# Attention's weighted sums as four 64x64 products per head pair, and the log row added by TensorE

### What is the reference?

```python
Xq = (H @ W_lin.T).reshape(bt, n, h, dh)
Xv = (H @ W_val.T).reshape(bt, n, h, dh)
e = jnp.einsum('behd,hd->beh', leaky_relu(Xq[:, src] + Xq[:, dst], 0.2), a)
e = e + jnp.log(A0[src, dst] + EPS)[None, :, None]
# softmax of e over the edges that share a src: attn
Vt = Xv[:, dst].transpose(1, 0, 2, 3)
Y = jax.ops.segment_sum(attn[..., None] * Vt, src, num_segments=n)
return Y.transpose(1, 0, 2, 3).reshape(bt, n, d) @ W_out.T
```

### What does the change do?

The sums take the tile's values and weights where they lie: one product of 64 x 64 by 64 for each batch (row group) and head (column group), eight per tile, into two banks. The staged weights of ScalarE and the value copies of GpSimd go; the copy of the sums to `yt` is split by batch instead of by head half, and TensorE's loop over the tiles is unrolled. `log_a` lies in the space of `value` and is split in the setup into three bf16 parts in partitions 0, 32 and 64 of `log_parts`; in each softmax chunk one more matmul with `part_rows` adds them, and VectorE takes maximum and difference straight from PSUM. The bank is released (`dense_in`) after the difference instead of after the addition.

```diff
             def _(pool):
...
-                    with pool.Fori(0, BT // 2) as i:
-                        for s in range(2):
-                            pool.wait_ge(y_out, q * BT + i * 2 + s + 1)
-                            pool.tensor_copy(vs[s], value[:, bass.ds(i * 2 + s, 1), :]).then_inc(staged, 1)
...
                     def dense(k):
                         pe.wait_ge(dense_in, q * CHUNKS + k + 1)
+                        pe.matmul(bank(k % 2), part_rows[:, :], log_parts[:, k * 512:(k + 1) * 512],
+                                  start=True, stop=False)
                         for j in range(3):
                             for e in range(EC):
                                 mm = pe.matmul(bank(k % 2), part[j][:, e, :], pairs[:, e, k * 512:(k + 1) * 512],
-                                               start=j + e == 0, stop=j == 2 and e == EC - 1)
+                                               start=False, stop=j == 2 and e == EC - 1)
...
                     def sums(t, s):
-                        u = q * BT + t
-                        pe.wait_ge(yt_in, u * 2 + 2)
-                        pe.wait_ge(ws_in, u * 2 + 2)
-                        pe.wait_ge(staged, u + 1)
+                        pe.wait_ge(yt_in, (q * BT + t) * 2 + 2)
+                        pe.sem_inc(pe_turns, 1)
                         for c in range(2):
-                            for h in range(2 * c, 2 * c + 2):
-
-                                mm = pe.matmul(bank(2 * s)[:, h * P:(h + 1) * P], vs[s][:, c * P:(c + 1) * P],
-                                               ws[s][:, h, :, :], start=True, stop=True)
+                            for h in range(2):
+                                for b in range(2):
+                                    rows_b = slice(b * N, (b + 1) * N)
+                                    mm = pe.matmul(bank(4 + s if b else 2 * s)[h * N:(h + 1) * N, c * N:(c + 1) * N],
+                                                   value[rows_b, t, (2 * c + h) * N:(2 * c + h + 1) * N],
+                                                   attn[rows_b, c, t, h, :], start=True, stop=True)
                         mm.then_inc(y_out, 1)
...
+                    pe.wait_ge(w_kept, (q + 1) * CHUNKS + 2)
                     sums(0, 0)
-                    with pe.Fori(0, BT // 2 - 1) as i:
...
+                    for t in range(1, BT):
+                        sums(t, t % 2)
+                        output(t - 1, (t - 1) % 2)
                     output(BT - 1, 1)
...
-                    def stage_weights(t, s):
-
-                        act.wait_ge(y_out, q * BT + t + 1)
-                        for b in range(2):
-                            nc.scalar.activation(ws[s][:, :, b, :].rearrange("p (c h) n -> p c h n", c=2),
-                                                 attn[:, :, bass.ds(t, 1), :, :].rearrange("p c t h n -> p c (t h) n"),
-                                                 ACT.Copy, scale=of_batch[:, b:b + 1]).then_inc(ws_in, 1)
-
                     def keep_sums_turned(t, s):
                         act.wait_ge(y_out, q * BT + t + 3)
-                        for h in range(2):
-                            half = slice(h * N, (h + 1) * N)
-                            src = bank(2 * s)[half, :].rearrange("p (c h r) -> p c h r", c=2, h=2)
-                            nc.scalar.copy(yt[s][half, :, :], src[:, :, h, :]).then_inc(yt_in, 1)
...
+                        for b in range(2):
+                            nc.scalar.copy(yt[s][:, :, b * N:(b + 1) * N],
+                                           bank(4 + s if b else 2 * s)[:, 0:P].rearrange("p (c r) -> p c r", c=2))\
+                                .then_inc(yt_in, 1)
...
-                tt(log_a[:, :], log_a[:, :], absent, ALU.add).then_inc(made, 1)
+                link(tt(log_a, log_a, absent, ALU.add))
+                for j in range(3):
+                    own_rows = slice(32 * j, 32 * (j + 1)) if j else slice(0, P)
+                    after = slice(32 * (j + 1), 96)
+                    link(nc.vector.tensor_copy(log_parts[own_rows, :], log_a[own_rows, :]))
+                    if j < 2:
+                        for r in range(j + 1, 3):
+                            rows_r = slice(32 * r, 32 * (r + 1))
+                            link(nc.vector.tensor_copy(log_parts[rows_r, :], log_a[rows_r, :]))
+                            link(tt(log_a[rows_r, :], log_a[rows_r, :], log_parts[rows_r, :], ALU.subtract))
+                link(nc.vector.memset(part_rows[:, :], 0.0))
+                for j in range(2):
+                    link(nc.vector.memset(part_rows[32 * j:32 * j + 1, :], 1.0))
+                nc.vector.memset(part_rows[64:65, :], 1.0).then_inc(made, 1)
...
-                        tt(x, bank(k % 2).rearrange("p (n m) -> p n m", m=N),
-                           log_a[:, k * 512:(k + 1) * 512].rearrange("p (n m) -> p n m", m=N), ALU.add)\
-                            .then_inc(dense_in, 1)
-                        dve.wait_ge(dense_in, v + 3)
-                        link(nc.vector.tensor_reduce(top, x, AX, ALU.max))
+                        dense_k = bank(k % 2).rearrange("p (n m) -> p n m", m=N)
+                        link(nc.vector.tensor_reduce(top, dense_k, AX, ALU.max))
 
                         link(ts(top, top, -BIG / 2, None, ALU.max))
-                        tt(x, x, top[:, :, None].broadcast_to([P, NODES, N]), ALU.subtract).then_inc(less_max, 1)
+                        tt(x, dense_k, top[:, :, None].broadcast_to([P, NODES, N]), ALU.subtract).then_inc(less_max, 1)
                         dve.wait_ge(less_max, v + 1)
+                        dve.sem_inc(dense_in, 1)
```

More of the change, by code:

```diff
@@ L1213, in graph_attention @@
         gather = sb("gather", [P, EDGES], BF16)
-        log_a = sb("log_a", [P, N * N])
+        log_parts, part_rows = sb("log_parts", [P, N * N], BF16), sb("part_rows", [P, P], BF16)
         ones = sb("l2_ones", [P, P], BF16)
@@ L1221, in graph_attention @@
         value = sb("value", [P, BT, D])
+        log_a = value[:, :, :].rearrange("p t d -> p (t d)")
         attn = sb("attn", [P, 2, BT, 2, N])
@@ L1229, in graph_attention @@
         tops, dens = sb("top", [P, 2, NODES]), sb("den", [P, 2, NODES])
-        vs = [leaky[2][:, s * D:(s + 1) * D] for s in range(2)]
-        ws = [leaky[s][:, :].rearrange("p (h b n) -> p h b n", h=HEADS, b=2) for s in range(2)]
         yt = [sb(f"yt{s}", [P, 2, P]) for s in range(2)]
         stat = sb("l2_stat", [P, 1, 8])
-        of_batch = sb("of_batch", [P, 2])
         even, even_parts = sb("even", [P, 2 * BT * 2]), sb("even_parts", [P, 3, 2 * BT * 2], BF16)
@@ L1240, in graph_attention @@
                                      "den_in", "made"))
-        xs_in, turned, xt_in, q_out, v_out, xq_in, v_in, ws_in, gather_out, leaky_in, score_out = (
-            sem(f"l2_{k}") for k in ("xs_in", "turned", "xt_in", "q_out", "v_out", "xq_in", "v_in", "ws_in",
+        xs_in, turned, xt_in, q_out, v_out, xq_in, v_in, gather_out, leaky_in, score_out = (
+            sem(f"l2_{k}") for k in ("xs_in", "turned", "xt_in", "q_out", "v_out", "xq_in", "v_in",
                                      "gather_out", "leaky_in", "score_out"))
@@ L1248, in graph_attention @@
                                      "attn_in", "turned2", "w_in"))
-        staged, y_out, yt_in, o_out, added = (sem(f"l2_{k}") for k in ("staged", "y_out", "yt_in", "o_out", "added"))
+        y_out, yt_in, o_out, added = (sem(f"l2_{k}") for k in ("y_out", "yt_in", "o_out", "added"))
         w_kept = sem("l2_w_kept")
@@ L1268, in _ @@
                     sp.dma_start(v, io[k]).then_inc(weights_in, 16)
-                sp.dma_start(log_a[:, :], io["adj_row"].broadcast_to([P, N * N])).then_inc(adj_in, 16)
+                sp.dma_start(log_a, io["adj_row"].broadcast_to([P, N * N])).then_inc(adj_in, 16)
             @block.gpsimd
@@ L1287, in _ @@
                             .then_inc(attn_in, 1)
-                    pool.wait_ge(w_kept, (q + 1) * CHUNKS + 2)
-                    pool.sem_inc(pool_turns, 1)
-                    with pool.Fori(0, BT // 2) as i:
-                        for s in range(2):
-                            pool.wait_ge(y_out, q * BT + i * 2 + s + 1)
-                            pool.tensor_copy(vs[s], value[:, bass.ds(i * 2 + s, 1), :]).then_inc(staged, 1)
             @block.tensor
@@ L1447, in _ @@
                 act.wait_ge(count_in, 1)
-                nc.scalar.activation(log_a[:, :], log_a[:, :], ACT.Ln).then_inc(log_in, 1)
+                nc.scalar.activation(log_a, log_a, ACT.Ln).then_inc(log_in, 1)
                 with act.Fori(0, BLOCKS) as q:
@@ L1507, in _ @@
                         keep(k)
-                    def stage_weights(t, s):
-                        act.wait_ge(y_out, q * BT + t + 1)
-                        for b in range(2):
-                            nc.scalar.activation(ws[s][:, :, b, :].rearrange("p (c h) n -> p c h n", c=2),
```

(26 more changed lines are left out.)

### What does the profiler show before the change?

One profiled execution on the slowest core, in us unless ns is written; L12 is line 12 of the kernel. 1 busy time (PEld: TensorE's weight loads), 2 busy tenths in 40 slices (PEclk: granted clock), 3 DMA queues, 4 the chain that ended last, 5 costly groups with the idle time before them and its releaser, 6 DMA issues. The chain is left out here.

```text
span 3339.9 us, 42547 instructions
## 1 busy us (share of the span) xinstructions
PE 2413.8 (72%) x11221; PEld 1371.4 (41%) x11234; DVE 1759.8 (53%) x5664; ACT 1067.5 (32%) x1842; POOL 378.7 (11%) x415
## 2 busy tenths in 40 slices
PE   3333310007798997297979797898999999999972
PEld 2222210004554444145454544674444466654431
DVE  5555578885544115765656565223544454434357
ACT  0000000001231223145454545454654454444322
POOL 0000000001011510101010101001211100000034
PEclk9999999999899997599989898999999999999985
DMA  4000000000011200100000000001000000000003
GB/s 133 0 0 0 0 0 0 0 0 0 10 38 42 101 38 0 45 1 1 0 0 0 0 0 0 0 0 38 0 13 0 0 26 0 0 13 0 0 0 100
DMA packets 20084, 49.98 MB, mean 15 GB/s; under 512 B 3216, under 2 KB 12176, under 8 KB 17488
## 3 DMA queue, kind: packets, MB, share of 16 engines
q1 hardware_dynamic: 17936, 41.15, 3.6%
q0 software_dynamic: 2112, 8.39, 0.7%
HBM read 34.86 MB, written 14.68 MB: 15 GB/s over the span
## 5 line engine op out<-in xcount | busy, mean ns | idle before, releaser
L1799 PE MATMUL ps<-T,wx 128*128 x2832 | 623.5, 381 | 9.8 <-DMA wx<-in_l_wx 9.8
L1844 ACT ACTIVATE gate<-ps,lstm_bias,lstm_scale 128x512 f32<-128x512 f32 (+1 forms) x504 | 358.0, 723 | 437.0 <-PE ps L1810 362.1
L1799 PEld LDWEIGHTS ps<-T,wx 128*128 128x128 f16 (+1 forms) x2832 | 313.0, 111 | 314.2 <-issue 103.0
L1810 PE MATMUL ps<-state,wh 128*128 128x512 f16 (+1 forms) x1728 | 322.5, 347 | 0.0
L1810 PEld LDWEIGHTS ps<-state,wh 128*128 128x128 f16 x1728 | 169.1, 98 | 147.5
L1037 PE MATMUL ps<-T,l_w 128*128 (+1 forms) x512 | 224.9, 592 | 1.0 <-DVE l_hstat L1135 1.0
L1878 DVE TENSOR_TENSOR gate<-gate 128x512 f32<-128x512 f32 (+1 forms) x72 | 44.0, 611 | 302.3 <-ACT gate L1844 294.2
L1909 POOL COPY T<-state 128x512 f16 (+1 forms) x144 | 100.1, 737 | 875.5 <-DVE state L1893 875.5
L253 PE MATMUL ps<-tab,big 64*64 64x64 f32 x12 | 2.7, 324 | 248.1 <-DVE big L480 248.1
L1891 DVE SCALAR_TENSOR_TENSOR gate<-gate 128x512 f32<-128x512 f32 (+1 forms) x144 | 93.4, 649 | 121.6 <-ACT gate L1854 121.6
L204 ACT ACTIVATE col<-ps 64x1 f32<-64x1 f32 x62 | 10.2, 165 | 420.2 <-PE ps L222 420.2
(11 more groups left out here) (417 smaller groups left out, 4308.3 us busy)
## 6 DMA issues: line engine op xcount, KB each, us to landing
X<-in_x POOLq DMA_DIRECT2D x4, 2048.0 KB, 21.8
out<-X SPq DMA_DIRECT2D x8, 1024.0 KB, 8.1
split_raw<-in_l_split SPq DMA_DIRECT2D x16, 384.0 KB, 3.1
split_raw<-in_l_split SPq DMA_DIRECT2D x6, 1024.0 KB, 5.1
split<-split_halves SPq DMA_DIRECT2D x6, 1024.0 KB, 3.8
wx<-split SPq DMA_DIRECT2D x3, 1024.0 KB, 5.9
wh<-split SPq DMA_DIRECT2D x3, 1024.0 KB, 4.8
log_a<-in_adj_row SPq DMA_DIRECT2D x1, 2048.0 KB, 10.1
```

Of the source, the lines that this page charges most:

```text
L1799: mm = pe.matmul(bank, weight, x, start=k == 0 and a + b == 0, stop=t == 0 and k == 1 and (p == 1 or a == 1))
L1810: mm = pe.matmul(gate_bank(c, q), w_h[:, a, k, col:col + P], state[last][:, b, k, 0:C], start=False, stop=k == 1 and a == 1)
L1844: ins = nc.scalar.activation(gate[c][q][:, 0:C], ps[:, (c * 4 + q) * 512:(c * 4 + q) * 512 + C], ACT.Tanh if q == 2 else ACT.Sigmoid, bias ...
```

### How fast was the old version?

| what | before |
|---|---|
| median of 3 runs | 3339.69 us (3338.83 to 3341.11) |
| profiled execution | 3341.66 us, span 3339.9 us |
| busy, TensorE matmul / weight load | 2413.8 us (72%) / 1371.4 us (41%) |
| busy, VectorE | 1759.8 us (53%) |
| busy, ScalarE / GpSimd | 1067.5 us (32%) / 378.7 us (11%) |
| granted TensorE clock, mean | 0.945 |

### What was expected?

The prediction took VectorE to bound the setup before the block loop and to pace the sums' additions. It summed 3339.7 + 28 (setup) - 6.4 (softmax) - 8 (starts of the sums) = 3353 us, range 3343 to 3361.

### Faster or slower?

Run time stayed within half a per cent, up by 0.39%.

The changed kernel takes 3352.17 us (median of 7 runs, 3349.44 to 3355.97) against 3339.69 us before (3335.84 to 3341.11). The ratio is 1.0039, 95% interval 1.0028 to 1.0051: slower by 0.4%, 12.5 us. The profiled execution has a span of 3349.9 us, 10.0 us more than before.

The account below looks back on a forecast made before the run.

Parts of the forecast that it names:

- The setup grows by 28 us, all on the path: Setup before the block loop: six casts and three subtractions of 4096 columns lengthen VectorE's chain by 28 us.
- The softmax gives back 6.4 us: Softmax chunks: VectorE loses an add, TensorE gains a matmul; 1.6 us less a block, 6.4 us in four.
- The starts of the sums give back 8 us: Weighted sums, last kept weights to first addition (5.76 us): 2 us less a block, 8 us in four.
- The rest of the sums cannot shrink, since VectorE sets the pace: Additions to X, 2.11 us apart: VectorE's chain already sets the pace, so less work on other engines cannot shorten it.
- A lower clock in the thinner sums: Weighted sums: a lower clock would push against the way to no loss; no size or separate chance given.
- The strongest way to no loss: Starts shrink 3.5 us and softmax 3.4 us a block, returning 28 us, ending at 3340; chance of the same time 0.13.

### Why was the prediction right?

The forecast was 3353 us with a range of 3343 to 3361, and 3352.17 us were measured. **Main cause, shown:** the setup's split of the row of logarithms (the log row) into three bf16 parts, six casts and three subtractions of 4096 columns on VectorE, stands in front of TensorE's first product that needs the setup, and so in front of the whole block loop. That product moved from 1407.71 to 1434.33 us, +26.6 us, and the block loop gives back only about half of that. With the split cut to a single cast, and the rest of the change left in place, the kernel took 3328.23 us, 11 us less than before the change.

Point by point:

- *The setup grows by 28 us, all on the path.* Right. Between the end of the addition with which the setup used to end and TensorE's first product, 28.2 us of VectorE's work were put in (1406.04 to 1434.28, the end of the last memset), with casts of 2.28 to 2.37 us and subtractions of 4.42. In the profiled execution VectorE reached that addition 1.65 us earlier than before, hence +26.6; 1.38 us of this were there already when the attention's setup began. The casts run at nearly twice the rate of the subtractions: 4096 columns in 2.28 us against 4.42. The Trainium skill's page "VectorE: DVE Perf Modes" states in "Mode 2×_2P — use both read ports for one tensor" that a copy from SBUF can read one tensor through both ports and an operation on two tensors cannot; the trace agrees, 4.42 / 2.28 = 1.94, though no run here shows that the ports are the reason.
- *The softmax gives back 6.4 us*, since an add of 0.69 us leaves the loop of two chunks and a shorter product enters it. The mechanism was right, the size was off: 3.9 us in the whole change, 4.0 with the log row moved alone (3362.47 us for that kernel). The forecast of 1.6 us a block counted 0.5 us for each of three pairs of chunks and for the last add. The pair fell from 8.15 to 7.76 us, 0.39 and not 0.5: on the timeline the add's slot of 0.73 us goes, the extra matmul puts in 0.21 us, and behind the subtraction, where VectorE now signals that the bank is free, 0.22 us pass before the normalisation (1543.35 to 1543.57) where it was 0.04 us before (1519.01 to 1519.05); 0.73 - 0.21 - 0.18 leaves 0.34 of the 0.39. The last term was not in the forecast. The granted clock hides a part of the gain in the sum over the blocks. In six microseconds around the first dense product it was 0.54 to 0.56 in three blocks of the kernel before, whose softmax took 42.24 to 42.34 us, and 0.74 in the other, which took 40.87; after the change it was 0.50 to 0.55 in all four, and they took 40.91 to 41.01. At like clock the change is worth 1.3 us a block.
- *The starts of the sums give back 8 us*, without the staged weights and copied values. Right: 9.0 us, from 24.02 to 15.00 in four blocks; with the thin sums alone the same starts, and 3332.35 us for the kernel.
- *The rest of the sums cannot shrink, since VectorE sets the pace.* Right, and shown: with VectorE's loop over the additions written out the changed kernel took 3337.82 us, 14.3 us less, with no change on TensorE. The change frees 76.8 us of ScalarE and 25.4 us of GpSimd over the whole program, and nothing of it shortened the sums behind their first addition.
- *A lower clock in the thinner sums* was only named as a possibility, without a price. It came: after the change the granted clock was 0.50 (1.2 GHz) from the start of the sums to the first addition, behind 1.87 us in which TensorE stood idle, and the second addition came 2.65 us behind the first, against 2.12 before; the additions lost 1.6 us in four blocks. The kernel with the thin sums alone had this step at both levels of the clock. From the first to the second addition, block by block (columns: length, busy TensorE, granted clock, DMA share, GB/s):

```profile
1542.97:1545.10 2.13, 2.13 (x38) 1.00 0.03 8
1708.98:1711.62 2.64, 2.64 (x28) 0.50 0.00 0
1876.50:1879.14 2.64, 2.64 (x28) 0.50 0.00 0
2041.26:2043.13 1.87, 1.87 (x37) 1.00 0.05 9
```

- *The strongest way to no loss (28 us given back).* It did not happen; 12.9 us were given back by softmax and starts together, 14.4 by the forecast.

That the forecast hit within 1 us is in part luck. Its three terms add up to +13.6 us and to +13.7 in the profile, because a softmax that gave 2.5 us too little is made up by starts that gave 1.0 more and a setup that cost 1.4 less. The additions add 1.6 us, and two terms that it didn't have take off more: the score stages, untouched by the change, took 3.0 us less, and everything behind the attention 2.4 us less in the profiled execution. In the second to fourth blocks of the six kernels run here the score stages take 86.5 to 90.0 us, and they differ by up to 2.8 us within one kernel; so these terms are read as scatter and not as gains, and their cause was not sought. The log row moved alone cost 23.1 us and the thin sums alone gave 7.1, that is +16 us, against 12.5 together. In the profiled execution with the log row moved alone, the sums ran worse than before though they were not changed (starts 25.87 us instead of 24.02, additions 128.99 instead of 126.14, with a granted clock of 0.50 at the first start); these 4.7 us would cover the difference, which is near the spread of the runs. Why they ran worse stays open.

### What carries over to other kernels?

An operation moved out of a loop into a setup is paid where the setup stands: if the loop's first instruction waits for it, all of it counts, and 27 us of one-time work outweighed 32 adds of 0.69 us of which only a part was on the path. Such a setup is worth reading instruction by instruction: two of the six casts here write again what the first one wrote in all partitions, and as an instruction on 128 partitions takes no longer than one on 32 (next section), the first two subtractions could be one. By the durations of the trace that is 2 x 2.3 + 4.4, about 9 us, an estimate that no run tested; it would not have turned the loss into a gain. Before thinning an engine's work, find what sets the step: here the additions came every 2.1 us with TensorE named in most waits, yet VectorE's own chain of add, statistics and loop turn was the pace. Writing out that loop took 14.3 us off the changed kernel, twice the 7.1 us that the thin sums alone took off the kernel before. Where an idle time of the same length (0.70 us) turns up at every turn of a loop, whatever engine is named, suspect the loop.

### What was not expected of the hardware?

- A turn of VectorE's loop, with its waits and counters, costs 0.70 - 0.23 = 0.47 us between two instructions, more than the addition itself (0.42 us).
- Instructions on 32 partitions take about what those on 128 take: the casts of 4096 columns 2.28 and 2.37 us, the subtraction 4.42 and the add on 128 partitions 4.42 us. A memset of one row of 128 elements took 0.17 us.
- The thin sums are less thin than they look. On the timeline of the changed kernel, first block, at a granted clock of 1.00 (2.4 GHz), a tile's eight products took 0.46 us, but their weight loads came only after 0.33 us in which none ran, in tile after tile:

```profile
1576.33 0.32 PEld L1411 LDWEIGHTS ps<-attn,value 64*64 64x64 f32 x16 [0.33 <-issue]
1576.33 0.46 PE L1411 MATMUL ps<-attn,value 64*64 64x64 f32 x16
1576.88 0.73 PEld L1421 LDWEIGHTS ps<-l_wo,yt 128*128 128x128 f32 x4 [0.23 <-issue]
```

  The Trainium skill's page "TensorEngine Tiling (Array Packing)", "Key Properties", says that changing the tiling mode drains TensorE; the 0.33 us in front of each change from 128 x 128 to 64 x 64 products agrees with it, though no run here isolates it. Where TensorE does not wait, a tile of the block takes it 1.46 us (1573.42 to 1574.88) against 1.76 before (1546.80 to 1548.56): 0.3 us less, though the busy time of the sums of a tile fell from 1.05 to 0.46 us.
- The granted clock in the six microseconds of the first dense product differs between kernels that do the same there, 0.50 (1.2 GHz) in the changed kernel, and 0.74 (part of the stretch at 2.4 GHz) with the additions' loop written out; each softmax then takes 41.0 or 39.8 us. The kernel with the thin sums alone has both in one execution: 40.79 and 40.85 us in two blocks at 0.76 and 0.75, 42.52 and 42.22 in two at 0.51 and 0.56. Windows of the first two kernels, columns: length, then as in the busy table of the page, then granted clock, DMA share and GB/s:

```profile
1525.10:1531.10 6.00, 5.72 (x14) 2.11 (x15) 0.04 (x1) 0.00 (x0) 0.00 (x0) 0.50 0.01 3
```

```profile
1524.80:1530.80 6.00, 5.73 (x21) 2.32 (x22) 1.30 (x4) 0.00 (x0) 0.00 (x0) 0.74 0.01 3
```

  TensorE had stood idle for 4.24 us before the first dense product in the one and 4.25 us in the other. What decides between the two was not found.
